# Token maximum from per-token extremes, quantisation of tokens block by block, and mask looks kept out of the last two groups

## The diff under test

Each token's maximum and minimum of x are found on VectorE right after the tile is added in attention (32 more reductions). The scale of the normalised tokens comes from these, with mean and reciprocal deviation applied to 32 numbers a partition. The tokens are normalised and quantised one tile at a time: four tiles ahead of the first block of matmuls, the other twelve between the reductions that VectorE makes under the blocks. TensorE and ScalarE turn and copy two pairs of tiles between one block and the next. Six of the nine turns of weights stay before the scale, three (those of the down weights) go behind the first block. The mask looks are spread at 8/5 tiles a group in place of 4/3. Three hardware loops are unrolled.

```diff
+            def turn_pair(n):
+                pe.wait_ge(sem("staged"), n * 2 + 2)
+                pe.wait_ge(sem("tokens_copied"), n + 1)
+                for c in range(DC):
+                    for k in range(2):
+                        last = tr(ps[:, 6 + n % 2, ...], stage[:, n % 2, k, P * c:P * c + P], ident[:, :])
+                last.then_inc(sem("tokens_turned"), 1)
...
             def ffn0():                                   # TensorE
-                turn_weights(0, len(turns))
+                turn_weights(0, 6)
                 spread_max("x", 1)
-                turn_tokens("f0")
-                with pe.Fori(0, QB) as tb:
+                turn_pair(T // 2)
+                turn_pair(T // 2 + 1)
+                for tb in range(QB):
                     pe.wait_ge(sem("tokens_copied"), TURN["f0"] * T // 2 + 2 * tb + 4)
...
+                    if tb == 0:
+                        turn_weights(6, len(turns))
+                    if tb < QB - 1:
+                        turn_pair(T // 2 + 2 * tb + 2)
+                        turn_pair(T // 2 + 2 * tb + 3)
...
             def ffn0():                                   # ScalarE
                 root("f0")
-                turn_weights(0, len(turns))
-                turn_tokens("f0")
+                turn_weights(0, 6)
...
+                copy_pair(0)
+                copy_pair(1)
...
+                    if tb == 0:
+                        turn_weights(6, len(turns))
+                    if tb < QB - 1:
+                        copy_pair(2 * tb + 2)
+                        copy_pair(2 * tb + 3)
...
+            def extremes(n):                              # VectorE
+                v.tensor_reduce(ends[:, 0, n:n + 1], x_res[:, n, :], AX.X, ALU.max).then_inc(sem("ends_found"), 1)
+                v.tensor_reduce(ends[:, 1, n:n + 1], x_res[:, n, :], AX.X, ALU.min).then_inc(sem("ends_found"), 1)
...
                     v.bn_stats(ln_st[:, n, :], x_res[:, n, :]).then_inc(sem("stats_done"), 1)
+                    if l == 0:
+                        extremes(n)
...
-                        for tile in range((qg - HG) * 4 // 3, (qg - HG + 1) * 4 // 3):
+                        for tile in range(min((qg - HG) * 8 // 5, T), min((qg - HG + 1) * 8 // 5, T)):
                             look(tile)
...
                 moments(x_res, LN_EPS, "f0")
-                normalise_all("f0", xn_all)
-                xf = xn_all.rearrange("p t d -> p (t d)")
-                v.tensor_reduce(amax1[:, 0:1], xf, AX.X, ALU.max, apply_absolute_value=True).then_inc(sem("amax_made"), 1)
+                dve.wait_ge(sem("ends_found"), 2 * T)
+                step(v.tensor_tensor(ends, ends, <ln_mean broadcast>, ALU.subtract))
+                step(v.tensor_tensor(ends, ends, <ln_rstd broadcast>, ALU.mult))
+                v.tensor_reduce(amax1[:, 0:1], ends, AX.X, ALU.max, apply_absolute_value=True).then_inc(sem("amax_made"), 1)
                 spread_max("x", 1, 0)
-                step(whole(xf, xf, 0))
-                stage_tokens("f0", lambda dst, i: back(dst, token(xn_all, i), 0))
+                def stage_token(i):
+                    t = x_pair[:, i % 2, :]
+                    step(v.tensor_scalar(t, x_res[:, i, :], <mean>, <rstd>, ALU.subtract, ALU.mult))
+                    step(whole(t, t, 0))
+                    dve.wait_ge(sem("tokens_turned"), T // 2 + i // 2 + 1)
+                    back(stage[:, i // 2 % 2, i % 2, :], t, 0).then_inc(sem("staged"), 1)
+                for i in range(TB):
+                    stage_token(i)
...
+                        if tb < QB - 1 and u in (2, 4, 6, 8):
+                            stage_token(TB * (tb + 1) + u // 2 - 1)
```

More of the change, by code:

```diff
@@ L150, in decoder @@
         ln_rstd = sb("ln_rstd", [P, T])
+        ends = sb("ends", [P, 2, T])
         neg_max = sb("neg_max", [P, 1])
@@ L635, in turn_tokens @@
                         last.then_inc(sem("tokens_turned"), 1)
+            def turn_pair(n):
[3 more added lines that the diff above has]
+                    for k in range(2):
+                        last = tr(ps[:, 6 + n % 2, (2 * c + k) * P:(2 * c + k + 1) * P], stage[:, n % 2, k, P * c:P * c + P], ident[:, :])
+                last.then_inc(sem("tokens_turned"), 1)
             def judge(l):
@@ L776, in ffn0 @@
                             for c in range(DC):
-                                last = mm(ps[:, u % 4, :], w[:, c, P * r:P * r + P], xnT[:, c, ds(tb * QW, QW)], start=c == 0, stop=c == DC - 1)
+                                last = mm(ps[:, u % 4, :], w[:, c, P * r:P * r + P], xnT[:, c, tb * QW:tb * QW + QW], start=c == 0, stop=c == DC - 1)
                             last.then_inc(sem("hidden_done"), 1)
+                    if tb == 0:
[3 more added lines that the diff above has]
+                        turn_pair(T // 2 + 2 * tb + 3)
                 spread_max("h", 2)
@@ L1031, in ffn0, with copy_pair @@
                 root("f0")
-                turn_weights(0, len(turns))
-                turn_tokens("f0")
+                turn_weights(0, 6)
+                def copy_pair(n):
+                    act.wait_ge(sem("tokens_turned"), T // 2 + n + 3)
+                    nc.scalar.copy(xnT[:, :, 2 * P * n:2 * P * n + 2 * P], ps[:, 6 + n % 2, :].rearrange("p (c n) -> p c n", c=DC)).then_inc(sem("tokens_copied"), 1)
+                copy_pair(0)
+                copy_pair(1)
                 def whole(t, q):
@@ L1039, in ffn0 @@
                 act.sem_inc(sem("hidden_copied"), 4)
-                with act.Fori(0, QB) as tb:
+                for tb in range(QB):
                     for r in range(RC):
@@ L1044, in ffn0 @@
                             act.wait_ge(sem("hidden_done"), tb * 2 * RC + u + 1)
-                            nc.scalar.copy(dst[:, r, ds(tb * QW, QW)], ps[:, u % 4, :]).then_inc(sem("hidden_copied"), 1)
+                            nc.scalar.copy(dst[:, r, tb * QW:tb * QW + QW], ps[:, u % 4, :]).then_inc(sem("hidden_copied"), 1)
+                    if tb == 0:
[3 more added lines that the diff above has]
+                        copy_pair(2 * tb + 3)
                 for r in range(RC):
@@ L1351, in attention @@
                 statistics(x_res)
+                if l == 0:
+                    for n in range(T):
+                        extremes(n)
             def spread_max(tag, n, first):
@@ L1370, in row @@
                 return t[:, ds(r, 1), :].rearrange("p a n -> p (a n)")
-            xn_all = region(ARENA - T * D, T * D).rearrange("p (t d) -> p t d", t=T)
+            x_pair = region(ARENA - 2 * D, 2 * D).rearrange("p (k d) -> p k d", k=2)
             def normalise_all(tag, to):
@@ L1376, in normalise_all @@
                     v.tensor_scalar(to[:, t, :], x_res[:, t, :], ln_mean[:, t:t + 1], ln_rstd[:, t:t + 1], ALU.subtract, ALU.mult).then_inc(sem("normalised"), 1)
-                dve.wait_ge(sem("normalised"), T if tag == "f0" else 2 * T)
+                dve.wait_ge(sem("normalised"), T)
             def ffn0():
@@ L1381, in ffn0 @@
                 moments(x_res, LN_EPS, "f0")
-                normalise_all("f0", xn_all)
-                xf = xn_all.rearrange("p t d -> p (t d)")
-                v.tensor_reduce(amax1[:, 0:1], xf, AX.X, ALU.max, apply_absolute_value=True).then_inc(sem("amax_made"), 1)
+                dve.wait_ge(sem("ends_found"), 2 * T)
+                step(v.tensor_tensor(ends[:, :, :], ends[:, :, :], ln_mean[:, :].unsqueeze(1).to_broadcast([P, 2, T]), ALU.subtract))
+                step(v.tensor_tensor(ends[:, :, :], ends[:, :, :], ln_rstd[:, :].unsqueeze(1).to_broadcast([P, 2, T]), ALU.mult))
@@ L1385, in ffn0 @@
+                v.tensor_reduce(amax1[:, 0:1], ends[:, :, :].rearrange("p i t -> p (i t)"), AX.X, ALU.max, apply_absolute_value=True).then_inc(sem("amax_made"), 1)
                 spread_max("x", 1, 0)
-                step(whole(xf, xf, 0))
-                stage_tokens("f0", lambda dst, i: back(dst, token(xn_all, i), 0))
[L1388 to L1393, removed]
+                def stage_token(i):
+                    t = x_pair[:, i % 2, :]
+                    step(v.tensor_scalar(t, x_res[:, i, :], ln_mean[:, i:i + 1], ln_rstd[:, i:i + 1], ALU.subtract, ALU.mult))
+                    step(whole(t, t, 0))
+                    dve.wait_ge(sem("tokens_turned"), T // 2 + i // 2 + 1)
+                    back(stage[:, i // 2 % 2, i % 2, :], t, 0).then_inc(sem("staged"), 1)
@@ new lines, in ffn0 @@
+                for i in range(TB):
+                    stage_token(i)
+                for tb in range(QB):
+                    for u in range(2 * RC):
+                        r, m = u // 2, u % 2
+                        dve.wait_ge(sem("hidden_copied"), tb * 2 * RC + u + 5)
+                        v.tensor_reduce(amax[:, m, tb * RC + r:tb * RC + r + 1], (up, gate)[m][:, r, tb * QW:tb * QW + QW], AX.X, ALU.max,
+                                        apply_absolute_value=True).then_inc(sem("hidden_max"), 1)
```

(2 more changed lines are left out.)

## What the kernel has to compute

```python
x = x + _L0_xattn_ref(_layernorm(x, axis=-1), ctx_1024, ctx_1024, ...)
x = x + _L0_ffn_ref(_layernorm(x, axis=-1), L0_ffn_w_gate, L0_ffn_w_up, L0_ffn_w_down)

def act_qdq(x):                       # ACT_BITS = 16
    qmax = 2.0 ** (ACT_BITS - 1) - 1.0
    scale = jnp.maximum(jnp.max(jnp.abs(x)) / qmax, 1e-12)   # one scale for the whole tensor
    return jnp.clip(jnp.round(x / scale), -qmax - 1.0, qmax) * scale
...
x = act_qdq(x)
up = act_qdq(x @ lpbq_dequant(w_up).T)
gate = act_qdq(x @ lpbq_dequant(w_gate).T)
sig = fixed_qdq_u16(jax.nn.sigmoid(gate))
gate = act_qdq(gate * sig)
o = act_qdq(gate * up)
return o @ lpbq_dequant(w_down).T
```

## Baseline

| | before |
|---|---|
| median of 3 runs | 1620.75 us |
| the profiled execution's own time | 1618.94 us |
| its span in the trace | 1617.3 us |
| mean granted TensorE clock | 0.894 |
| PE busy | 1300.0 us (80%) |
| ACT busy | 1023.4 us (63%) |
| DVE busy | 638.6 us (39%) |
| PE busy from 500 to 514 us | 3.64 us of 14.00, clock 0.50 |
| PE busy from 534 to 546 us | 7.21 us of 12.00, clock 0.64 |
| PE busy from 566 to 628 us | 62.00 us of 62.00, clock 1.00 |

### One profiled run, no edit

The page is one execution under the profiler, slowest core; times in us unless marked ns, Lnnn a source line. Parts: engine busy times, 40 slices in busy tenths (PEclk is TensorE's granted clock), DMA queues, the critical chain, the costliest instruction groups (busy, mean ns, idle before and its releaser), DMA issues.

```text
span 1617.3 us, 29841 instructions
## 1 busy us (share of the span) xinstructions
PE 1300.0 (80%) x12278; PEld 586.6 (36%) x12279; DVE 638.6 (39%) x886; ACT 1023.4 (63%) x1255; POOL 130.6 (8%) x156
## 2 busy tenths in 40 slices
PE   7859999999994797307759999999993409999960
PEld 4323333333332443206423333333331305666640
DVE  4444553344344535785452233233136502222213
ACT  4549999999992334870259999999992102222210
POOL 1130000000000000000040000000000160000026
PEclk9979999999996898658879999999996559999995
DMA  7572221311211001003072010100005221111114
GB/s 269 214 248 82 86 94 32 103 35 50 62 43 32 0 0 43 0 0 131 8 276 86 2 42 2 42 2 2 2 2 207 122 97 36 45 45 44 44 49 136
DMA packets 46304, 113.85 MB, mean 70 GB/s; under 512 B 4761, under 2 KB 24857, under 8 KB 44986
## 3 DMA queue, kind: packets, MB, share of 16 engines
q1 hardware_dynamic: 39528, 92.48, 16.6%
q0 software_dynamic: 6368, 18.94, 3.6%
q10 hardware_dynamic: 290, 0.70, 0.1%
HBM read 70.68 MB, written 41.74 MB: 70 GB/s over the span
## 4 chain that ended last, share of the span: by engine, by line
PE 75%; DVE 8%; ACT 7%; POOL 4%; issue 3%; DMA 3%; DVEq 0%; POOLq 0%; SPq 0%; ACTq 0%
PE ps L670 23%; PE ps L683 21%; PE ps L823 9%; PE ps L777 5%; PE ps L840 4%; PE ps L790 3%; PE ps L565 2%; ACT streams L1018 2%; POOL xs L514 2%; POOL arena L529 2%; PE ps L697 2%; PE ps L634 1%; PE ps L608 1%; DMA arena<-stack_q 1%; PE ps L832 1%
## 5 line engine op out<-in xcount | busy, mean ns | idle before, releaser
L1018 ACT ACTIVATE streams<-ps 128x1024 f32<-128x1024 f32 x832 | 765.6, 1263 | 9.7 <-PE ps L670 9.1
L670 PE MATMUL ps<-arena 99*32 99x512 bf16 x6656 | 465.7, 383 | 15.5 <-DMA arena<-stack_q 15.3
L683 PE MATMUL ps<-streams,arena 128*32 128x512 f32 x3328 | 430.6, 593 | 1.0 <-ACT streams L1018 1.0
L670 PEld LDWEIGHTS ps<-arena 99*32 99x32 bf16 x6656 | 153.6, 96 | 421.6 <-ACT streams L1018 216.5
L823 PE MATMUL ps<-arena,streams 128*128 x312 | 143.4, 603 | 2.5 <-ACT streams L1073 2.5
L1288 DVE COPY streams<-ps 128x512 f32<-128x512 f32 x32 | 22.1, 692 | 300.4 <-PE ps L683 300.4
L683 PEld LDWEIGHTS ps<-streams,arena 128*32 128x32 f32 x3328 | 101.2, 111 | 87.7 <-ACT streams L1018 2.8
L1529 DVE TENSOR_TENSOR streams<-ps,streams 128x512 f32<-128x512 f32 x39 | 27.0, 692 | 224.9 <-ACT streams L1086 224.9
L1291 DVE RECIPROCAL streams<-streams 128x512 f32<-128x512 f32 x32 | 107.3, 3353 | 1.1
L1086 ACT ACTIVATE streams<-ps 128x512 f32<-128x512 f32 x39 | 23.3, 597 | 123.4 <-PE ps L823 123.4
L777 PE MATMUL ps<-streams 128*128 x192 | 82.7, 593 | 0.4 <-ACTq L1039 0.4
(11 more groups left out here) (211 smaller groups left out, 1190.6 us busy)
## 6 DMA issues: line engine op xcount, KB each, us to landing
arena<-stack_q SPq DMA_DIRECT2D x8, 1584.0 KB
arena<-stack_k SPq DMA_DIRECT2D x8, 1287.0 KB
stage<-in_mask_Bx1xSxS_if SPq DMA_DIRECT2D x16, 400.5 KB, 3.2
stage<-in_mask_Bx1xSxS_if SPq DMA_DIRECT2D x16, 400.0 KB, 3.2
stack_q<-w_ffn SPq DMA_DIRECT2D x8, 768.0 KB, 3.9
xs<-w_ffn POOLq DMA_DIRECT2D x1, 4992.0 KB, 20.0
streams<-xs SPq DMA_DIRECT2D x39, 128.0 KB, 2.0
ys<-w_in POOLq DMA_DIRECT2D x39, 128.0 KB, 2.0
```

Source lines behind the costliest of these rows:

```text
L670: last = mm(ps[32 * c:32 * c + 32, 2 * b + i, :], k_stack[0:STACK + NPART, blk, h, at:at + 32], q_ring[0:STACK + NPART, qb % 2, h, :], sta ...
L683: last = mm(ps[32 * i:32 * i + 32, 6 + g % 2, :], v_aug[:, k, g // 2 * 4 + i, g % 2 * DK:g % 2 * DK + 32], ring[:, (2 * t + i // 2) % RING ...
L1018: nc.scalar.activation(ring[:, n % RING, :], ps[:, 2 * (n % 3):2 * (n % 3) + 2, :].rearrange("p b n -> p (b n)"), ACT.Exp, scale=DK ** -0. ...
```

## Expected

Where the change acts, VectorE's serial work was taken to bound the kernel first, then TensorE. The terms 10 + 10.3 - 9.7 - 1 gave 9.6 us saved, forecasting 1611.5 us with a range of 1607 to 1616.5.

## Timing with the edit

Faster: a run takes 0.79% less time than it did.

The changed kernel takes 1609.22 us (median of 4 runs, 1607.49 to 1609.66) against 1621.65 us for the kernel before in the same comparison (4 runs, 1620.69 to 1622.63). The ratio is 0.9921 with a 95% interval of 0.9904 to 0.9939: about 12.4 us less.

The account below looks back on a forecast made before the run.

Parts of the forecast that it names:

- The wait behind the last group: After the last attention group: without the mask looks projection pairs run back to back, variance ready some 10 us sooner.
- The two extremes of a tile: On VectorE as tiles are added: about 0.7 us a tile, with the last tile's staying exposed.
- The scale: Reciprocal deviation to first matmul: normalising and maximum leave, six weight turns hold the maximum; 12.7 us in place of 23.0.
- What the blocks give back: Three boundaries between up and gate blocks give back 9.7 us; low clock at the first matmuls may cost 1 us.
- Net of the token path: Variance through the four blocks: 10.3 us saved ahead of them, 9.7 and 1 us given back.
- The way to the other side: Gaps between blocks lower the clock, boundaries grow to 6 us: 20 us and more lost, about 1623 us; chance of slower 0.03.
- what follows is unchanged: Behind the four blocks of up and gate matmuls: no change in time.

## Afterwards

### Why the prediction was right

It gave 1611.5 us with 1607 to 1616.5, and 1609.22 was measured. The main cause of the gain is one line: the mask looks are spread at 8/5 tiles a group in place of 4/3, and so no longer stand behind the last attention group. Put alone into the kernel before, that line gave 1607.34 us against 1620.31, a ratio of 0.9922, where the whole change gave 0.9921. The rest of the change, alone, gave 1618.39 us and 0.9988.

The gain was forecast less well than the time. The sum gave 9.6 us saved, and 12.4 were measured. The kernel before stood at 1621.65 us in that comparison and not at the 1620.75 that the sum starts from, which by luck hides 0.9 us of the miss.

**The wait behind the last group.** The forecast was that the variance would be ready some 10 us sooner, since TensorE stood still for 10.52 us between two pairs of output projections while VectorE read mask pieces that each came by a DMA. It was ready 11.2 us sooner (9.49 in place of 20.68 us after the last heads). This term was sized too small by 1.2 us, and is most of the difference between the sum (9.6 us) and the stage (11.1 us). Left out was that the four tiles of projections, once in one piece, run partly at full clock. With the line on the looks put alone into the kernel before, they took 5.70 us against 2 x 3.64 = 7.28, at a granted clock of 0.77 over 499 to 508 us, where it had been 0.50 from 500 to 521. The 10.52 us of the wait and these 1.58 account for the 12.08 us by which the variance came sooner there. The two extremes of a tile were to cost about 0.7 us, exposed on the last tile, and in the changed kernel they take 0.89 back. The size is about right and the place is not: 0.81 of it is that the extremes of the earlier tiles delay the last add. Those of the last tile cost 0.08, as they fill a wait of 0.48 us that VectorE had there without them.

**The scale.** The forecast was that small reductions take the place of 5.26 us of normalising and 4.42 of a maximum, but that the maximum waits for the sixth weight turn and its copy, which come first in TensorE's order. It was ready at 510.88 us and was taken at 514.75. The first matmul was to start 12.7 us after the reciprocal deviation, and started 12.57 after it (522.77 - 510.20). That near hit is in part luck: four tiles of tokens took 4.49 us and not 3.8, while the six weight turns took 4.50 and not 4.7 and the spread of the maximum 1.73 and not 2.1, and the stated terms add up to 12.4 and not 12.7. Spreading the maximum ahead of four of the turns brought the first matmul 3.0 us nearer to the variance, so that wait was real.

**What the blocks give back.** Before, the four blocks ran without a gap; now TensorE turns tokens between them. 9.7 us for three boundaries and 1 us for the clock were forecast, and 10.5 were measured. The sum holds by luck, as two errors inside it cancel. The boundaries took 8.3 us (4.57, 1.85 and 1.85), as the token turns ran beside the last hidden copy, and the two token copies followed that copy at once (571.75 to 572.74 us). The low clock took 2.25 us (the first block 23.13 us, the others 20.88): the first five matmul records ran at 1.2 GHz. With the token turns of 16 tiles before it, as in the kernel before, the first block had run at full clock throughout. The Trainium skill, "TensorE: Matmul & The Clock Gate", has in "What's actually happening" an array at half rate after idleness and at full rate after sustained work. The trace agrees: the granted clock was 0.50 up to 527 us, behind 4.7 us of which TensorE was busy for 2.23, and 0.99 from there to the end of the block.

**Net of the token path.** Forecast 10.3 - 9.7 - 1 = -0.4 us, that is nothing, and nothing it is in the stage: 130.08 us from the last heads to the maximum of the hidden values before, 129.94 with the token path alone. The timed runs of that kernel were 1.9 us faster than those of the kernel before, and no trace shows where. Part of the poor return is that small tiles are dear on VectorE. Rounding 4096 elements in one instruction took 2.35 us, and 16 instructions of 256 take 16 x 0.35 = 5.6. The Trainium skill, "VectorE: DVE Perf Modes", says in its section on the TRN2 errata that operations from SBUF pay a fixed latency per instruction, which many small tiles pay each time. The trace agrees in kind (0.35 us for 256 elements against 2.35/16 = 0.15 in the large one). Twelve of the sixteen tiles are hidden under the matmuls, so this costs only on the first four, the 4.49 us above.

**The way to the other side.** A clock that falls at each boundary, at a cost of 20 us and more, did not come. From 527 to 546 us the clock was 0.99, in the boundaries from 546 to 550 and from 571 to 573 us it was 1.00, and the three later blocks took 20.88 us each.

**Outside the stage.** The profiled pair differs by 1.3 us ahead of the last heads and by 1.03 the other way behind the maximum, where "what follows is unchanged" was forecast. The first of these is there before the first group's division (136.64 us before, 135.33 after). In the traces of the four kernels tried beside them that event lay anywhere from 135.37 to 137.98, whatever their looks or tokens did. Behind the maximum the five other traces have 986.7 to 988.5 us, and with the line on the looks alone it is 988.05 against 988.10 for the whole change. It is not shown that the token path has a part in either.

### What to carry to other kernels

Look at what an engine does behind the last step of a long stage: side work that is free in every period, because there the engine would wait for others anyway, costs its full length in the last one, and spreading it so that it ends a period earlier costs nothing (looks in the group before the last left attention at 358.60 us from the first group's division to the last one's). Before cutting work ahead of a join, look at what else the join's engine must finish first: a maximum that came early waited 3.9 us behind six weight turns, and changing that order alone was worth 5.0 us in the stage. And price what a pipelined version pays at each boundary and at its start, here 8.3 us of boundaries and 2.25 of low clock, against what it takes off the front.

### What the runs showed of the hardware

What TensorE does just before a block changed the block's own time. With two token turns of 1.12 us and waits between them ahead of it, the first block took 23.13 us at a granted clock of 0.50 for its first 4.3 us. With 12 records of weight turns (2.97 us) and 8 of token turns (1.10 us) close together ahead of it, the clock was 1.00 from its start, and the stretch from first matmul to maximum fell by 2.25 us. The other runs fit: with the token path alone, and with the looks up to the group before the last, two spaced token turns stood ahead and the first block took 23.10 and 23.60 us, and in the kernel before and with the looks alone, where the turns of 16 tiles stood ahead, the clock was 1.00. So moving weight turns to right before the matmuls gained twice here: the scale no longer waited for them, and the first block took 20.87 us.
